# Query softmax rebuilt, the batch loop written out, two query pairs moved into the context product

## What was changed

The loop over the batches is written out, so that every turn has instructions of its own. The query softmax no longer copies the scores from PSUM: VectorE takes the maximum from PSUM and writes the difference to SBUF, the scale of the scores moves into ScalarE's exponent, the scale of the high half moves into the sum (one more small operation), and the low half is taken by GpSimd in place of the subtraction. The query pairs 0 and 1 are multiplied inside the context product, after its first and second part; the transposed keys get a layout by blocks of 128; the split of the normalised x stands before the gate on VectorE; each y_pair comes two steps later, the last two beside the output pairs. The output bias is added in the pass that scales the rows, and the pass of its own goes away. The store and load order of x2t on the queue moves too.

```diff
-Q_BANKS = [(0, 1), (2, 3)]
+Q_BANKS = [(0, 1), (0, 1), (0, 1), (2, 3), (0, 1), (2, 3), (0, 1), (2, 3)]
...
-            with eng.Fori(0, B - 2) as i:
-                body(Turn(i, 1), Turn(i, 0), True)
+            for i in range(B - 2):
+                body(Turn(None, i + 1), Turn(None, i), True)
...
-            def q_subtract(a, s):
-                pool.wait_ge(q_max, a.at(8, s + 1))
-                e = ke[:, (s % 4) * 2:(s % 4) * 2 + 2, :].rearrange("p t (h d) -> p (t h) d", d=DH)
-                m = qmx[:, s % 4, :].unsqueeze(2).to_broadcast([P, 2 * HEADS, DH])
-                nc.gpsimd.tensor_tensor(e, e, m, ALU.subtract).then_inc(q_sub, 1)
-
...
+            def q_low(a, s):
+
+                pool.wait_ge(qs_hi, a.at(8, s + 1))
+                nc.gpsimd.tensor_tensor(qs[:, s % 2, :, LO, :], ke[:, (s % 4) * 2:(s % 4) * 2 + 2, :],
+                                        qs[:, s % 2, :, HI, :], ALU.subtract).then_inc(qs_lo, 1)
 
...
-                    for s in range(PAIRS + 1):
-                        if s < PAIRS:
-                            q_subtract(a, s)
+                    for s in range(PAIRS):
+                        q_divide(a, s)
                         if s >= 1:
-                            q_divide(a, s - 1)
+                            q_low(a, s - 1)
                     for p in range(PAIRS + 1):
                         if p < PAIRS:
                             inverse_norm(a, p)
+                        if p == 0:
+                            q_low(a, PAIRS - 1)
                         if p >= 1:
                             add_x(a, p - 1)
 
...
-            def q_copy(a, s):
-                act.wait_ge(q_ready, a.at(8, s + 1))
-                if s == 0:
-                    act.wait_ge(kx_lo, a.at(4, 4))
-                elif s >= 4:
-                    act.wait_ge(qs_lo, a.at(8, s - 3))
-                b = Q_BANKS[s % 2][0]
-                nc.scalar.activation(ke[:, (s % 4) * 2:(s % 4) * 2 + 2, :], ps[:, b:b + 2, :], ACT.Copy,
-                                     scale=1.0 / (S_Z * S_W)).then_inc(q_copied, 1)
-
             def q_exponent(a, s):
                 act.wait_ge(q_sub, a.at(8, s + 1))
                 two = ke[:, (s % 4) * 2:(s % 4) * 2 + 2, :]
-                nc.scalar.activation(two, two, ACT.Exp).then_inc(q_exp, 1)
+                nc.scalar.activation(two, two, ACT.Exp, scale=1.0 / (S_Z * S_W)).then_inc(q_exp, 1)
 
             def q_high(a, s):
                 act.wait_ge(q_nrm, a.at(8, s + 1))
                 if s >= 2:
                     act.wait_ge(q_in[s % 2], a.at(64, 16 * (s // 2)))
-                nc.scalar.activation(qs[:, s % 2, :, HI, :], ke[:, (s % 4) * 2:(s % 4) * 2 + 2, :], ACT.Copy,
-                                     scale=S_Q).then_inc(qs_hi, 1)
+                elif s == 1:
+                    act.wait_ge(kt_in[LO], a.at(64, 64))
+                else:
+
+                    act.wait_ge(kx_lo, a.at(4, 4))
+                    act.wait_ge(kt_in[HI], a.at(64, 64))
+                    act.wait_ge(kt_in[LO], a.at(64, 64))
+                nc.scalar.activation(qs[:, s % 2, :, HI, :], ke[:, (s % 4) * 2:(s % 4) * 2 + 2, :],
+                                     ACT.Copy).then_inc(qs_hi, 1)
 
...
+                    q_exponent(a, 0)
+                    q_exponent(a, 1)
+                    q_high(a, 0)
...
-                for s in range(PAIRS + 2 if a else 0):
-                    if s < PAIRS:
-                        q_copy(a, s)
-                    if 1 <= s <= PAIRS:
-                        q_exponent(a, s - 1)
-                    if s >= 2:
-                        q_high(a, s - 2)
-                    if s == 2:
+                for s in range(2, PAIRS if a else 0):
+                    if s == 3:
                         act.wait_ge(bd_f, a.at(1, 1))
                         nc.scalar.activation(bd[:, HI, :], bdf, ACT.Copy).then_inc(bd_hi, 1)
-                    if s == 6:
-                        act.wait_ge(m_bo, a.at(1, 1))
+                    if s == 7:
+                        act.wait_ge(m_read, a.at(4, 4))
                         nc.scalar.activation(mm[:, HI, :, :], mf, ACT.Copy).then_inc(m_hi, 1)
+                    q_exponent(a, s)
+                    q_high(a, s - 1)
                 for p in range(PAIRS + 2 if a else 0):
                     if p < PAIRS:
                         sum_squares(a, p)
+                    if p == 0:
+                        q_high(a, PAIRS - 1)
                     if p >= 2:
                         x2_high(a, f, p - 2)
                     if more and p in CTX_AT:
...
-            def q_maximum(a, s):
-                dve.wait_ge(q_copied, a.at(8, s + 1))
-                nc.vector.tensor_reduce(qmx[:, s % 4, :],
-                                        ke[:, (s % 4) * 2:(s % 4) * 2 + 2, :].rearrange("p t (h d) -> p (t h) d", d=DH),
-                                        X, ALU.max).then_inc(q_max, 1)
+            def q_subtract(a, s):
+
+                dve.wait_ge(q_ready, a.at(8, s + 1))
+                b = Q_BANKS[s][0]
+                q = ps[:, b:b + 2, :].rearrange("p t (h d) -> p (t h) d", d=DH)
+                nc.vector.tensor_reduce(qmx[:, s % 4, :], q, X, ALU.max).then_inc(q_max, 1)
+                dve.wait_ge(q_max, a.at(8, s + 1))
+                if s >= 4:
+                    dve.wait_ge(qs_lo, a.at(8, s - 3))
+                nc.vector.tensor_tensor(ke[:, (s % 4) * 2:(s % 4) * 2 + 2, :].rearrange("p t (h d) -> p (t h) d", d=DH),
+                                        q, qmx[:, s % 4, :].unsqueeze(2).to_broadcast([P, 2 * HEADS, DH]),
+                                        ALU.subtract).then_inc(q_sub, 1)
 
             def q_total(a, s):
                 dve.wait_ge(q_exp, a.at(8, s + 1))
                 nc.vector.reduce_sum(qsum[:, s % 4, :],
                                      ke[:, (s % 4) * 2:(s % 4) * 2 + 2, :].rearrange("p t (h d) -> p (t h) d", d=DH),
                                      X).then_inc(q_sum, 1)
-                dve.wait_ge(q_sum, a.at(8, s + 1))
+                dve.wait_ge(q_sum, a.at(16, 2 * s + 1))
+                nc.vector.tensor_scalar(qsum[:, s % 4, :], qsum[:, s % 4, :], 1.0 / S_Q, None, ALU.mult).then_inc(q_sum, 1)
+                dve.wait_ge(q_sum, a.at(16, 2 * s + 2))
                 nc.vector.reciprocal(qrcp[:, s % 4, :], qsum[:, s % 4, :]).then_inc(q_rcp, 1)
-
-            def q_low(a, s):
-                dve.wait_ge(qs_hi, a.at(8, s + 1))
-                low(qs[:, s % 2, :, LO, :], ke[:, (s % 4) * 2:(s % 4) * 2 + 2, :], S_Q,
-                    qs[:, s % 2, :, HI, :]).then_inc(qs_lo, 1)
 
...
             def m_rows(a, half):
-                dve.wait_ge(kr_done, a.at(1, 1))
+                dve.wait_ge(kr_done, a.at(2, 2))
                 dve.wait_ge(m_ready, a.at(2, half + 1))
                 for j in (2 * half, 2 * half + 1):
-                    nc.vector.tensor_scalar(mf[:, j, :], ps[:, M_BANK, (j % 2) * DIM:(j % 2 + 1) * DIM],
-                                            krcp[:, j:j + 1], S_M / S_W, ALU.mult, ALU.mult).then_inc(m_read, 1)
+
+                    nc.vector.scalar_tensor_tensor(out=mf[:, j, :], in0=ps[:, M_BANK, (j % 2) * DIM:(j % 2 + 1) * DIM],
+                                                   scalar=krcp[:, j:j + 1], in1=bo_b[:, :], op0=ALU.mult,
+                                                   op1=ALU.add).then_inc(m_read, 1)
 
...
-                if f:
-                    gate(f)
-                else:
-                    dve.wait_ge(s_in, 48)
-                    nc.vector.tensor_scalar(g_b[:, :], g_b[:, :], DIM**0.5 * OS, None, ALU.mult).then_inc(g_done, 1)
-                    dve.wait_ge(g_done, 1)
+                    dve.wait_ge(kr_done, a.at(2, 1))
+                    nc.vector.tensor_scalar(krcp[:, :], krcp[:, :], S_M / S_W, None, ALU.mult).then_inc(kr_done, 1)
                 for o in range(CC if a else 0):
                     dve.wait_ge(z1_hi, a.at(2, o + 1))
                     low(opnd[:, LO, o, :], stage[:, o, :], S_Z, opnd[:, HI, o, :]).then_inc(z1_split, 1)
-                if not f:
+                if f:
+                    gate(f)
+                else:
+                    dve.wait_ge(s_in, 48)
+                    nc.vector.tensor_scalar(g_b[:, :], g_b[:, :], DIM**0.5 * OS, None, ALU.mult).then_inc(g_done, 1)
+                    nc.vector.tensor_scalar(bo_b[:, :], bo_b[:, :], S_M, None, ALU.mult).then_inc(g_done, 1)
+                    dve.wait_ge(g_done, 2)
                     for i in range(W_PARTS - B_PARTS, W_PARTS):
                         split_weight(i)
                 if a:
+                    q_subtract(a, 0)
+                    q_total(a, 0)
+                    q_subtract(a, 1)
...
-                for s in range(PAIRS + 2):
-                    if a and s == 2:
+                for s in range(2, PAIRS + 1):
+                    if a and s == 3:
 
                         dve.wait_ge(cx_ready, a.at(1, 1))
```

(132 more changed lines are left out.)

## The program it belongs to

```python
# x, ctx: (16, 256, 2048) = batch, channels, tokens
def _L0_xattn_ref(q, k, v, Wq, Wk, Wv, Wo, bo, g):       # q = layernorm(x), k = v = ctx
    qh = jnp.einsum('bcn,oc->bon', q, Wq).reshape(b, HEADS, DIM_HEAD, -1)
    kh = jnp.einsum('bcn,oc->bon', k, Wk).reshape(b, HEADS, DIM_HEAD, -1)
    vh = jnp.einsum('bcn,oc->bon', v, Wv).reshape(b, HEADS, DIM_HEAD, -1)
    qh = jax.nn.softmax(qh, axis=-2) * SCALE              # over the 64 of a head
    kh = jax.nn.softmax(kh, axis=-1)                      # over the 2048 tokens
    context = jnp.einsum('bhdn,bhen->bhde', kh, vh)
    out = jnp.einsum('bhde,bhdn->bhen', context, qh).reshape(b, HIDDEN, -1)
    out = jnp.einsum('bcn,oc->bon', out, Wo) + bo[None, :, None]
    norm = jnp.maximum(jnp.sqrt(jnp.sum(out * out, axis=1, keepdims=True)), 1e-12)
    return out / norm * g * np.sqrt(DIM)

x = x + _L0_xattn_ref(_layernorm(x), ctx, ctx, ...)
# then, on rows of 2048: top 2 of 8 experts of rank 64, weighted by the gate
x = x + sum_e w_full[:, e] * (_layernorm(x) @ lora_A[e].T @ lora_B[e].T)
```

## Baseline

| what | value |
|---|---|
| time, median of 3 runs | 2485.28 us (2483.89 to 2486.71) |
| the profiled execution | 2485.34 us, span 2483.5 us |
| TensorE busy | 2203.8 us (89%), 17264 matmuls |
| VectorE busy | 1724.5 us (69%) |
| ScalarE busy | 1129.7 us (45%) |
| GpSimd busy | 1158.3 us (47%) |
| mean granted TensorE clock | 0.953 |
| ScalarE, query copy from PSUM (L465) | 128 x 1024 ns |
| GpSimd, query subtraction (L356) | 128 x 1903 ns |
| GpSimd, query division (L362) | 128 x 2639 ns |
| VectorE, query maximum (L719) | 128 x 1214 ns |
| chain that ended last | PE 62%, DVE 22%, issue 5%, DMA 4%, ACT 3%, POOL 2% |

### Profiler output for the unedited kernel

The page is one execution under the profiler, slowest core; times in us unless marked ns, Lnnn a source line. Parts: engine busy times, 40 slices in busy tenths (PEclk is TensorE's granted clock), DMA queues, the critical chain, the costliest instruction groups (busy, mean ns, idle before and its releaser), DMA issues.

```text
span 2483.5 us, 43668 instructions
## 1 busy us (share of the span) xinstructions
PE 2203.8 (89%) x17264; PEld 1492.5 (60%) x17264; DVE 1724.5 (69%) x2599; ACT 1129.7 (45%) x1521; POOL 1158.3 (47%) x802
## 2 busy tenths in 40 slices
PE   5689899898998989899898998989989898998986
PEld 2456657576564756657566565765647566575764
DVE  5677858577685776757677685776757767576762
ACT  5445444444444444454454544444444444444430
POOL 0263644616355252654626446163553626446263
PEclk8899999999999999999899999999999999999998
DMA  9356664746756566565746656566565756656450
GB/s 290 97 127 137 136 120 111 145 102 136 136 121 135 109 149 128 124 123 118 148 109 136 122 116 139 106 148 120 127 128 111 157 124 132 120 115 150 74 126 35
DMA packets 695685, 315.72 MB, mean 127 GB/s; under 512 B 668880, under 2 KB 669264, under 8 KB 687184
## 3 DMA queue, kind: packets, MB, share of 16 engines
q1 hardware_dynamic: 695504, 312.86, 58.5%
HBM read 111.48 MB, written 33.55 MB: 58 GB/s over the span
## 4 chain that ended last, share of the span: by engine, by line
PE 62%; DVE 22%; issue 5%; DMA 4%; ACT 3%; POOL 2%; SPq 1%; POOLq 0%; DVEq 0%; ACTq 0%
PE ps L857 16%; PE ps L858 16%; PE ps L859 16%; DVE kx L587 6%; PE ps L905 4%; PE ps L901 4%; PE ps L902 4%; DVE qmx L719 4%; DMA kq<-kx 4%; DVE qsum L725 4%; DVE x2t L739 1%; DVE ct_m L826 1%; ACT ke L465 1%; DVE ct_m L816 1%; SPq L252 1%
## 5 line engine op out<-in xcount | busy, mean ns | idle before, releaser
L356 POOL TENSOR_TENSOR ke<-ke,qmx 128x1024 f32<-128x1024 f32 x128 | 243.6, 1903 | 511.1 <-DVE qmx L719 511.1
L587 DVE SCALAR_TENSOR_TENSOR kx<-ke,kx 128x1024 f16<-128x1024 f32 (+1 forms) x192 | 369.9, 1927 | 86.5 <-DMA kq<-kx 42.7
L857 PE MATMUL ps<-ct_m,kq 128*128 128x256 f16 x1024 | 295.2, 288 | 83.0 <-DVE ke L760 83.0
L362 POOL TENSOR_TENSOR ke<-ke,qrcp 128x1024 f32<-128x1024 f32 x128 | 337.7, 2639 | 5.0 <-DVE qrcp L729 5.0
L857 PE MATMUL ps<-kq,ct_m 128*128 128x128 f16 (+1 forms) x1536 | 315.2, 238 | 21.4 <-ACT ke L440 13.9
L857 PE MATMUL ps<-xh,wb 128*128 128x256 f16 x1024 | 280.5, 274 | 59.3 <-DVE x2t L739 56.3
L858 PE MATMUL ps<-kq,ct_m 128*128 128x128 f16 (+1 forms) x1536 | 315.2, 238 | 0.0
L859 PE MATMUL ps<-kq,ct_m 128*128 128x128 f16 (+1 forms) x1536 | 314.3, 238 | 0.0
L465 ACT ACTIVATE ke<-ps 128x1024 f32<-128x1024 f32 x128 | 131.0, 1024 | 373.2 <-PE ps L859 373.2
L858 PE MATMUL ps<-ct_m,kq 128*128 128x256 f16 x1024 | 295.3, 288 | 0.0
L859 PE MATMUL ps<-ct_m,kq 128*128 128x256 f16 x1024 | 294.4, 288 | 0.0
(11 more groups left out here) (151 smaller groups left out, 5439.4 us busy)
## 6 DMA issues: line engine op xcount, KB each, us to landing
stage<-in_x SPq DMA_DIRECT2D x32, 1024.0 KB, 5.7
x2t<-in_xt SPq DMA_DIRECT2D x64, 512.0 KB, 5.9
out<-x2t SPq DMA_DIRECT2D x64, 512.0 KB, 4.5
stage<-in_ctx SPq DMA_DIRECT2D x30, 1024.0 KB, 5.4
wb<-in_aT SPq DMA_DIRECT2D x1, 4096.0 KB, 16.8
x2t<-in_bT SPq DMA_DIRECT2D x2, 2048.0 KB, 15.7
kq<-kx SPq DMA_TRANSPOSE x256, 4.4
stage<-in_ctx SPq DMA_DIRECT2D x3, 512.0 KB, 6.5
```

What stands on the lines that cost most here:

```text
L356: nc.gpsimd.tensor_tensor(e, e, m, ALU.subtract).then_inc(q_sub, 1)
L362: nc.gpsimd.tensor_tensor(e, e, r, ALU.mult).then_inc(q_nrm, 1)
L587: return nc.vector.scalar_tensor_tensor(out=out_, in0=raw, scalar=scale, in1=high, op0=ALU.mult, op1=ALU.subtract)
L857: nc.tensor.matmul(acc, l_hi, r_hi, start=first, stop=False)
```

## Timing with the edit

The edit saved 3.4% of the run time.

The changed kernel takes 2399.27 us (median of 4 runs, 2398.72 to 2402.34); the kernel before took 2485.99 us in the same comparison. The ratio is 0.9655, with a 95% interval of 0.9638 to 0.9672: 86.7 us less. The forecast was 2330 us, in a range of 2275 to 2395; the time lies just outside it. The profiled execution took 2402.34 us, with a span of 2400.5 us, TensorE 2194.6 us (91%) busy and a mean granted clock of 0.958.

The account below looks back on a forecast made before the run. TensorE was taken to bound the kernel over most of a turn. From 2485 us, 86 us for the written-out loop and 68 us for the softmax term left 2331, rounded to 2330 us; range 2275 to 2395 us.

Parts of the forecast that it names:

- the loop: Writing out the loop over batches: 4.6 us of gap and about 2 us of lost clock, 13 times, 86 us won.
- the jump: The loop's jump back, read as the cause of TensorE's 13 gaps with no releaser, 60.1 us in total.
- the softmax term: Rebuilt softmax, early query pairs and late y pairs: 11.5 us a turn won, 7 paid back; 4.5 us times 15, 68 us.
- The old waits: TensorE's waits for the finished second projection (3.8 us a turn) and scaled output (5.2 us) should go.
- The new wait before query pair 0: TensorE waits 3.7 us for the split of the normalised x, which takes 4.48 us and ends at 1132.2.
- 1.6 us for pair 1: The gate on VectorE delays the subtraction that frees the bank for pair 1, costing 1.6 us more.
- The prediction's way to slower: Gap is instruction supply; written-out turns pay 8 us, not 4.6, context gaps eat the rest: about 2520 us; slower 0.03.

## Afterwards

### Why the prediction was wrong

**The measured gain is the loop.** With the loop written out and nothing else, the old kernel took 2397.9 us; the whole change takes 2399.3 us; and everything but the loop 2482.5 us, against 2485.1 us before. The prediction gave the loop 86 us, as 4.6 us of gap and 2 us of lost clock, 13 times. It measured 87.2 us. The reading of 13 waits with no releaser as the jump was right, and so was adding the clock: the key projection behind the jump ran at a granted 0.79 and now runs at 1.00. (The prediction calls a turn about 152 us long; it is 150.2 us. No term of its sum uses this.)

The Trainium skill, "Advanced Engine Details and Errata", section Control Flow Timing, puts a compare-and-branch at about 108 ns. The gap measured here was 4.75 us in one turn, so it holds far more than the branch itself. What fills the rest of the gap, no run here shows.

**The step that failed is the softmax term.** The rebuilt softmax, the early query pairs and the late second projections were forecast to win 4.5 us a turn, 68 us in all. They measured 2.6 us in all by themselves, and nothing on top of the written-out loop. The term put at nothing a wait that cost 51.5 us, TensorE's wait for the output matrix. Its parts:

- *The old waits go.* The prediction took 9 us of waits a turn, for the finished second projection and for the scaled output, to disappear. They did: 139.3 us in all became 17.7 us. VectorE's subtraction from PSUM cost 1.225 us, against an estimate of 1.2 us. GpSimd's new pass, the low half, cost 2.18 us on average and not the 1.9 us of the one that it replaced.
- *The new wait before query pair 0.* Forecast at 3.7 us, measured at 4.0 us in a turn of the middle. TensorE had its first context part done at 1092.9 us, and VectorE's split of the normalised x, begun at 1092.4 us, took until 1096.8 us. With 1.6 us for pair 1 and some clock the prediction paid back 7 us a turn here; the changed kernel shows 4.0 us of waiting and 2.4 us of clock, 6.4 us. That the sum is near is luck in part. The clock was taken too small: the 12 matmuls of pair 0 ran at 0.43 us each in place of 0.22. And the 1.6 us did not come, because those slow matmuls gave VectorE the time: with the split cut to a sixteenth of its columns the clock held, and pair 1 waited 1.6 us, as forecast. This cut brought 65.9 us.
- *The wait that was not foreseen.* TensorE waits 2.8 us a turn for the output matrix, and the clock behind it costs 1.4 us more. ScalarE works its list in order, and the matrix's high half stood behind the high half of a query pair that waits 3.3 us for a transposing DMA; VectorE then stopped 4.5 us for it, its softmax with it. The prediction followed the new order on TensorE, VectorE and GpSimd, but not ScalarE's list against the two halves of the buffer that the DMA reads. With that one instruction moved up a place the kernel took 2347.8 us: 51.5 us of the 69 us between forecast and measurement. Behind the other 18 us stand, in that kernel, 23.8 us of waits for the finished second projection, which the prediction took to go; that they are the whole of it, no run shows.

**Where the gain went, in one turn, the jump left aside.** Before, 3.8 + 5.2 = 9.0 us of waits, and behind the longer one two windows with 3.62 us busy at a granted 0.50 and 4.00 us at 0.85, 1.8 + 0.6 = 2.4 us of work lost to the clock: 11.4 us. After, 4.0 + 2.8 + 0.5 = 7.3 us of waits, and 2.4 us of clock behind the first (3.08 us busy at 0.50 and 4.00 at 0.77, 1.5 + 0.9 us) and 1.4 us behind the second (14 matmuls at 0.21 us in place of 0.11): 11.1 us. The old turn with its loop written out took 143.4 us, the changed one 143.3 us. Four short waits and one of 5.2 us, with one drop of the clock, were exchanged for two long waits, each with a drop of its own.

The window at 0.85, in the kernel before:

```profile
1206.00:1210.00 4.00, 4.00 (x33) 3.33 (x32) 1.72 (x7) 1.36 (x5) 2.15 (x3) 0.85 1.03 161
```

**The rivals.** The prediction's way to slower was that written-out code stalls for instructions in several places. It is refuted: in the changed kernel TensorE has no wait on issue, VectorE's are 4.1 us in all (26.0 before) and ScalarE's 10.5 us (9.9 before), and the two instruction queues moved 2.21 + 0.43 = 2.64 MB in place of 2.77 + 0.10 = 2.87. That the softmax chain would give everything back later is refuted as well: with the matrix's high half moved up and the split cut, so that the long waits before query pair 0 and for the matrix are gone, the kernel took 2281.4 us, 117.9 us less, and with each one removed alone 51.5 and 65.9 us were won, which add up. The wait of pair 0 is not only a matter of its place on TensorE: with pairs 0 and 1 placed one context part later, the kernel took 2397.6 us, because pair 1 then waited 4.0 us for the subtraction of pair 0, behind split and gate. Whether the early query pairs pay at all, no run shows.

The high bound, 2395 us, left 65 us above the forecast for everything unforeseen. The wait for the output matrix with its clock took 51.5 us of it, and the other 18 us of the miss carried the time 4 us past the bound.

### What to carry to other kernels

When a change reorders the work, go through the list of every in-order engine, the idle ones first: put what another engine waits for ahead of what itself waits for a DMA. Here one instruction of 1.04 us behind a DMA wait cost 51.5 us. A wait on TensorE is to be priced with the clock behind it: shifting waits or splitting one into two can cost as much as it saves, even where the total of the waits falls. And before a gain is credited to the elaborate part of a change, run its simplest part alone.

### What the runs showed of the hardware

The jump back of a loop whose body is a whole batch cost TensorE 4.6 us of gap each time, and 6.8 us with what came behind it; written out, the same body ran without a gap.

Not every gap lowers the clock. In the kernel with the matrix's high half moved up and the split cut, TensorE waited 1.62 us in this window, and the granted clock stayed at 1.00 there and in every other window of 4 us of that turn (1000 to 1136 us):

```profile
1048.00:1052.00 4.00, 2.51 (x12) 1.19 (x13) 2.79 (x4) 1.06 (x1) 0.00 (x0) 1.00 0.06 23
```

TensorE's timeline has the wait:

```profile
1049.49 0.39 PE L867 MATMUL ps<-wq,opnd 128*128 128x512 f16 x1 [1.62 <-DVE ke L724]
```

In the changed kernel the matmuls ran at the 1.2 GHz level behind a wait of 2.76 us (granted 0.64 in the window in which it ended) and behind one of 3.97 us (0.50).

GpSimd and VectorE delay each other when both read SBUF. GpSimd's division of a query pair fell from 2639 to 1905 ns on average when VectorE's low half (two SBUF operands) no longer ran beside it. Within the kernel before, the division that ran beside such a pass took 2.88 us and the one that did not 1.91 us:

```profile
1152.60 1.91 POOL L362 TENSOR_TENSOR ke<-ke,qrcp 128x1024 f32<-128x1024 f32 x1
...
1159.15 2.88 POOL L362 TENSOR_TENSOR ke<-ke,qrcp 128x1024 f32<-128x1024 f32 x1
...
1158.54 1.73 DVE L587 SCALAR_TENSOR_TENSOR kx<-ke,kx 128x1024 f16<-128x1024 f32 x1
```

VectorE's low half of the output matrix took 1.22 us with GpSimd idle, in the changed kernel, and 2.35 us with a GpSimd division running since 0.6 us, in the one with the matrix's high half moved up. The Trainium skill, "SBUF — State Buffer", section "SBUF: two separate sides", calls the shared ports an exclusive lock that a VectorE instruction with two SBUF inputs and a GpSimd instruction take in turn. The trace agrees: the division began at 1123.64 us and ended at 1125.54, and VectorE's pass of 1.22 us, begun at 1124.27, ended only at 1126.62; GpSimd's next pass, begun at 1125.51, took 3.11 us in place of 2.13.
